# A seventh load slot, laid over dead edge columns, in the dense passes and the last layer of a graph kernel

## What was changed

`SLOTS` goes from 6 to 7. The new slot is not in `big`: eight columns of edge data (`idx_src`, `col_local`, `col_weight`, `score`, `same_flags`, and on one partition `block_at`, `whole`, `link`, `carries`) move into one tensor, `edge_mem`, and the seventh slot (slot 6) is a view of its first 4096 words, used once the sums over edges are done. In the dense passes a load `n` now goes to slot `n % 7` and waits for load `n - 7`. In the last layer five slots instead of four hold loaded rows; the two turn slots stay as they are.

```diff
-    SLOTS = 6
-    TURN_SLOTS, ROW_SLOTS = (2, 3), (4, 5, 0, 1)
+    SLOTS = 7
+    TURN_SLOTS, ROW_SLOTS = (2, 3), (4, 5, 6, 0, 1)
...
-        slot_mem, at = carve(big, 0, [SLOTS, SLOT])
+        slot_mem, at = carve(big, 0, [SLOTS - 1, SLOT])
...
-        idx_src = sb("idx_src", [P, T], I32)
-        col_local = sb("col_local", [P, T])
+        edge_cols = 4 * T + TC * P + 1 + 5 * T
+        edge_mem = sb("edge_mem", [P, max(edge_cols, SLOT)])
+        idx_src, cols_at = carve(edge_mem, 0, [T], I32)
+        col_local, cols_at = carve(edge_mem, cols_at, [T])
+        col_weight, cols_at = carve(edge_mem, cols_at, [T])
+        score, cols_at = carve(edge_mem, cols_at, [T])
+        same_flags, cols_at = carve(edge_mem, cols_at, [TC * P + 1])
+        block_at, cols_at = carve(edge_mem[0:1], cols_at, [T], I32)
+        whole, cols_at = carve(edge_mem[0:1], cols_at, [T])
+        link, cols_at = carve(edge_mem[0:1], cols_at, [T])
+        carries, cols_at = carve(edge_mem[0:1], cols_at, [2, T])
+        assert cols_at == edge_cols
+
+        def slot(n):
+
+            return edge_mem[:, 0:SLOT] if n % SLOTS == SLOTS - 1 else slot_mem[:, n % SLOTS]
...
-                            sp.dma_start(slot_mem[:, n % SLOTS, at:at + QUADS * x].rearrange("p (q x) -> p q x", q=QUADS),
+                            sp.dma_start(slot(n)[:, at:at + QUADS * x].rearrange("p (q x) -> p q x", q=QUADS),
                                          cells[:, :, 0:x]).then_inc(slot_here[n % SLOTS], 16)
...
-                    sp.dma_start(slot_mem[:, row_slot(i), 0:QUADS * x].rearrange("p (s x) -> p s x", s=QUADS),
+                    sp.dma_start(slot(row_slot(i))[:, 0:QUADS * x].rearrange("p (s x) -> p s x", s=QUADS),
                                  cells[:, :, 0:x]).then_inc(slot_here[row_slot(i)], 16)
...
-                dve.transpose(slot_mem[:, TURN_SLOTS[i % TURNS], 0:x].rearrange("p (b s c) -> p s b c", b=REGIONS[part][1], c=32),
-                              slot_mem[:, row_slot(i), 0:x].rearrange("p (s b c) -> p s b c", b=REGIONS[part][1], c=32)
+                dve.transpose(slot(TURN_SLOTS[i % TURNS])[:, 0:x].rearrange("p (b s c) -> p s b c", b=REGIONS[part][1], c=32),
+                              slot(row_slot(i))[:, 0:x].rearrange("p (s b c) -> p s b c", b=REGIONS[part][1], c=32)
                               ).then_inc(cells_turned, 1)
```

More of the change, by code:

```diff
@@ L185, in gnn_kernel @@
         upper_ring = [sb(f"upper_ring{h}", [P, H], I32) for h in range(2)]
-        col_weight = sb("col_weight", [P, T])
-        score = sb("score", [P, T])
         dup_val = sb("dup_val", [P, T + 2 * H])
@@ L195, in gnn_kernel @@
         weight_e = score
-        same_flags = sb("same_flags", [P, TC * P + 1])
         same = same_flags[:, 0:TC * P]
@@ L221, in gnn_kernel @@
         dup_scaled = sb("dup_scaled", [P, 4])
-        block_at = sb("block_at", [1, T], I32)
-        whole = sb("whole", [1, T])
-        link = sb("link", [1, T])
         needed_f = sb("needed_f", [1, 3])
@@ L284, in gnn_kernel @@
         assert at <= NB * 2 * D
-        carries = sb("carries", [1, 2, T])
         carry_cols = sb("carry_cols", [P, 2, TC])
@@ L1134, in add_part @@
                         at = j * QUADS * GT * w
-                        cells = slot_mem[:, n % SLOTS, at:at + QUADS * len(bs) * w].rearrange("p (q b c) -> p q b c", q=QUADS, c=w)
+                        cells = slot(n)[:, at:at + QUADS * len(bs) * w].rearrange("p (q b c) -> p q b c", q=QUADS, c=w)
                         for x, i in enumerate(BANKS_OF[part]):
@@ L1374, in use_slot @@
                 blocks_ = BLOCK_OF[part]
-                cells = slot_mem[:, TURN_SLOTS[i % TURNS], 0:len(blocks_) * w].rearrange("p (b x) -> p b x", x=w)
+                cells = slot(TURN_SLOTS[i % TURNS])[:, 0:len(blocks_) * w].rearrange("p (b x) -> p b x", x=w)
                 pe.wait_ge(cells_turned, i + 1)
```

## What the kernel has to compute

```python
def _propagate(x, src, dst, w, n):
    return jax.ops.segment_sum(w[:, None] * x[src], dst, num_segments=n)
...
h = jnp.maximum(_layernorm(x, axis=-1), 0.0)
x = x + _L0_gnn_ref(h, L0_gnn_weight_r, src, dst, edge_type_8)      # relations
h = jnp.maximum(_layernorm(x, axis=-1), 0.0)
x = x + _L1_gnn_ref(h, L1_gnn_W_attn, L1_gnn_b_attn, L1_gnn_w_out, src, dst)   # attention
h = jnp.maximum(_layernorm(x, axis=-1), 0.0)
x = x + _L2_gnn_ref(h, edge_index, edge_weight, ...)                # Chebyshev, K = 3: two propagations
h = jnp.maximum(_layernorm(x, axis=-1), 0.0)
x = x + _L3_gnn_ref(h, src, dst, edge_weight, L3_gnn_weight, L3_gnn_bias)      # out[dst] += w * (h @ W)[src]
```

## Baseline

| | us |
|---|---|
| time, median of 3 runs | 1961.72 (1961.63 to 1962.45) |
| profiled execution, own time | 1968.7 |
| profiled execution, span | 1966.8 |
| TensorE busy in the span | 1252.7 (64%) |
| VectorE busy in the span | 1085.4 (55%) |
| GpSimd busy in the span | 1231.2 (63%) |
| mean granted TensorE clock | 0.807 of full speed |
| 28 transposes of the last layer (L1931), busy | 96.2 |
| waits of TensorE's L1109 for loads of the matrix (big, attend_mem), whole span | 167.2 |

### One profiled run, no edit

How to read it: one execution, slowest core, us unless ns; L and a number is a source line. 1 busy time by engine, 2 the same in 40 slices (tenths; PEclk the granted TensorE clock), 3 DMA queues, 4 the chain that set the end, 5 groups by cost and what they waited for, 6 DMA issues and landing times.

```text
span 1966.8 us, 28395 instructions
## 1 busy us (share of the span) xinstructions
PE 1252.7 (64%) x7638; PEld 895.6 (46%) x7639; DVE 1085.4 (55%) x2793; ACT 235.9 (12%) x546; POOL 1231.2 (63%) x1329
## 2 busy tenths in 40 slices
PE   5455565455555447777777776999665006699688
PEld 3345555454555224444444444999621002254323
DVE  8766566566564537666666766777620000102688
ACT  3000000000000013222222321111100000001100
POOL 0677777677777877777777777777787776000000
PEclk8677767777776678888888887999787558799799
DMA  6655554545540123223322320000526006699497
GB/s 189 196 154 161 172 153 144 188 143 153 176 120 11 46 56 86 80 79 86 82 78 80 85 72 4 0 0 0 194 82 260 0 0 267 219 386 410 169 415 308
DMA packets 160997, 270.50 MB, mean 138 GB/s; under 512 B 51214, under 2 KB 107338, under 8 KB 157898
## 3 DMA queue, kind: packets, MB, share of 16 engines
q1 hardware_dynamic: 119338, 231.41, 32.7%
q0 software_dynamic: 38400, 37.91, 8.5%
q10 hardware_dynamic: 3232, 0.82, 0.2%
HBM read 213.61 MB, written 56.42 MB: 137 GB/s over the span
## 4 chain that ended last, share of the span: by engine, by line
POOL 30%; PE 28%; issue 19%; DVE 14%; DMA 7%; ACT 1%; DVEq 1%; POOLq 1%; SPq 0%; ACTq 0%
POOL pairs_by_src L788 19%; PE acc L1072 10%; POOL rings L771 9%; PE acc L1039 7%; PE acc L1109 7%; DMA rings<-relation_rows,idx_ring 5%; DVE stage_mem L1452 4%; DVE stage_mem L1449 2%; DVE big L1931 2%; DVE rings L1791 1%; DMA big<-pairs_by_src 1%; DVE rings L1440 1%; POOL fed_val L779 1%; PE acc L1082 1%; POOL fed_idx L780 1%
## 5 line engine op out<-in xcount | busy, mean ns | idle before, releaser
L1039 PE MATMUL acc<-rings 128*65 128x128 f32 x3328 | 481.5, 309 | 250.6 <-DMA rings<-relation_rows,idx_ring 247.7
L1039 PEld LDWEIGHTS acc<-rings 128*65 128x65 f32 x3328 | 420.0, 159 | 269.7 <-issue 256.5
L771 POOL DMA_INDIRECT rings<-relation_rows,idx_ring x416 | 413.7, 994 | 189.6 <-issue 126.8
L788 POOL DMA_INDIRECT pairs_by_src<-fed_val,fed_idx x416 | 423.8, 1019 | 131.8 <-issue 122.3
L771 POOL DMA_INDIRECT rings<-attention_rows,idx_ring x364 | 361.4, 993 | 118.3 <-issue 114.7
L1109 PE MATMUL acc<-big,attend_mem 128*64 128x512 f32 x700 | 175.6, 638 | 167.2 <-DMA big<-pairs_by_src 167.2
L1072 PE MATMUL acc<-Hn,rings 128*128 128x512 f32 (+2 forms) x416 | 219.4, 689 | 66.5 <-DVE rings L1440 66.0
L1072 PEld LDWEIGHTS acc<-Hn,rings 128*128 128x128 f32 x416 | 100.4, 252 | 172.2 <-issue 91.4
L1109 PEld LDWEIGHTS acc<-big,attend_mem 128*64 128x64 f32 x700 | 57.8, 146 | 263.6 <-DMA big<-pairs_by_src 177.5
L1508 DVE TENSOR_SCALAR rings<-iota_bf,col_local,score 128x256 f32<-128x256 bf16 x416 | 142.6, 412 | 41.5 <-PE acc L1039 39.9
L1484 DVE TENSOR_SCALAR rings<-iota_bf,col_local 128x256 f32<-128x256 bf16 x416 | 150.2, 361 | 0.0
(11 more groups left out here) (302 smaller groups left out, 1288.2 us busy)
## 6 DMA issues: line engine op xcount, KB each, us to landing
big<-pairs_by_src SPq DMA_DIRECT2D x54, 2048.0 KB, 13.0
pairs_by_src<-zeros SPq DMA_DIRECT2D x24, 1792.0 KB
big<-key_rows SPq DMA_DIRECT2D x52, 512.0 KB, 4.3
rings<-local_rows SPq DMA_DIRECT2D x52, 256.0 KB, 3.5
big<-pairs_by_src SPq DMA_DIRECT2D x12, 1024.0 KB, 11.2
rings<-relation_rows,idx_ring POOLq DMA_INDIRECT x416
pairs_by_src<-fed_val,fed_idx POOLq DMA_INDIRECT x416
relation_rows<-big SPq DMA_DIRECT2D x5, 1280.0 KB, 8.9
```

Source lines behind the costliest of these rows:

```text
L771: pool.indirect_dma_start(ring[h][:, u, 0:width], None, table, bass.IndirectOffsetOnAxis(ap=idx_ring[h][:, u:u + 1], axis=0),).then_inc(ga ...
L788: pool.indirect_dma_start(pairs_by_src, bass.IndirectOffsetOnAxis(ap=fed_idx[:, h, u:u + 1], axis=0), fed_val[:, h, u:u + 1], None).then_i ...
L1039: m = pe.matmul(node_sums[:, bass.ds(at[u] * P + w * P, P)], rows[h][:, u, :], onehot[h][:, u, w * P:(w + 1) * P], start=False, stop=False ...
```

## A guess before measuring

The prediction found no slot wait that sets the end: scatters hold the first pass, TensorE the second, turn slots the last layer. Gains of 0, 0 and some tenths gave 1961.72 - 0.2 = 1961.5 us, between 1957.5 and 1963.5.

## Timing with the edit

Change in run time: +3.3%.

The changed kernel takes 2028.44 us (median of 8, 2023.58 to 2031.46) against 1962.18 us (median of 8 again, 1958.77 to 1967.77): 3.3% slower, ratio 1.0333 with a 95% interval of 1.0317 to 1.0349. 1961.5 us, no change, had been predicted.

What follows compares the result with a forecast made beforehand.

Steps and rivals of the forecast that it cites:

- slower: Whole kernel: a loss if the deeper prefetch hindered the scatters or the stores of the support rows; chance 0.06.
- the strongest way to the other side: Last layer: one more load in hand takes 1 us from each of six periods, about 1955.5 us; faster by over 0.2%: 0.13.
- a hindrance of the scatters or of the stores of the support rows: Deeper prefetch getting in the way of these transfers, the only way to slower named; rated low, 0.06.
- A seventh slot frees no wait that sets the end: All passes: no TensorE or VectorE wait for want of a slot sets the end; first and second pass gain 0.
- the second dense pass: Third load of region high may come earlier, but TensorE is busy 71.64 of 72.00 us; gain 0.
- the fifth row slot: Last layer: rows land earlier but nothing waits for them, as two turn slots close each 17.08 us period; gain 0 or some tenths.
- the predicted gain of 0.2 us: Sum over first pass (0), second pass (0) and last layer (0 or some tenths): 1961.72 - 0.2 = 1961.5 us.

## Review

### Why the prediction was wrong

**The main cause.** The kernel became 66 us slower because the change put the block numbers that TensorE loads into registers at word 2177 of a shared tensor. Each load of eight words took 1.94 instead of 0.59 us. With seven unused words in front of them, and the seventh slot kept, the changed kernel took 1965.4 us beside 1964.3 us of the kernel before; with the kernel before and only this array shifted by one word it took 2030.5 us.

**The step that failed: what the change moves.** The prediction took the diff for a change of slots and summed only what a slot can do. It gave the new home of the nine arrays (nine are in the diff, not eight) no term at all, as if it made no difference where an array starts; that term measured 66 us, while slower had been given a chance of 0.06. The prediction named as the strongest way to the other side a gain in the last layer, and as the ways to a loss a hindrance of the scatters or of the stores of the support rows. The first did not come, and neither hindrance shows: from the last gather to the last scatter 487.2 us before and 483.7 us after, and from there to the end, with the stores of the support rows in it, 299.8 and 300.3 us. The loss came from none of these places.

**How 1.34 us per load become 66 us.** In the look-up loop TensorE's work is in order: at the end of a half step it loads the next eight registers, then waits for VectorE's one-hot rows, then fetches. Before, the 0.59 us load ended while VectorE was still working (one starts at 1008.1 us and ends at 1008.7, and the rows are ready at 1009.5), and the fetch started 0.04 us after the rows were ready. With 1.94 us it is the load that ends last (one from 1006.1 to 1008.0 us, with the rows ready at 1007.5 and the fetch at 1008.3), and the fetch starts 0.78 or 1.17 us after the rows. By the lists of costly groups the fetch matmuls (x416) waited 114.6 instead of 66.5 us. In these rows stand the busy time, the mean of one in ns, and the idle time before them with what ended it, first two of the kernel before and then the same two after:

```profile
L1072 PE MATMUL acc<-Hn,rings 128*128 128x512 f32 (+2 forms) x416 | 219.4, 689 | 66.5 <-DVE rings L1440 66.0 <-issue 0.5
L1080 PE MATMUL acc<-ident,stage_mem 128*64 128x128 f32 x104 | 22.8, 301 | 71.1 <-DVE stage_mem L1452 71.1
L1079 PE MATMUL acc<-Hn,rings 128*128 128x512 f32 (+2 forms) x416 | 246.8, 761 | 114.6 <-DVE rings L1447 57.6 <-issue 57.0
L1087 PE MATMUL acc<-ident,stage_mem 128*64 128x128 f32 x104 | 22.8, 301 | 64.0 <-DVE stage_mem L1459 64.0
```

That is 48.1 us. The rows of the fetch show a second part: the matmuls themselves took 246.8 instead of 219.4 us, mean 761 instead of 689 ns, 27.4 us more for the same work. The granted clock fell from 0.85 to 0.81 of full speed over the loop, that is, TensorE spent more of it at 1.2 instead of 2.4 GHz, with the longer waits ahead of its matmuls. With the seven unused words in place the clock was 0.85 again and the mean 693 ns. No run held the clock fixed, so that the clock made the matmuls longer is read from these figures and not tested. The Trainium skill, in "TensorE: Matmul & The Clock Gate", section "HAM oscillation — how this bites in real kernels", describes a kernel whose waits between groups of matmuls let the clock fall again and again; this trace agrees in direction, 0.85 to 0.81. The matmuls behind the look-up of node rows add 105.8 - 101.6 = 4.2 us, and the wait for VectorE's reduction gives back 71.1 - 64.0 = 7.1 us. Together 48.1 + 27.4 + 4.2 - 7.1 = 72.6 us; measured from its first to its last turned row the loop grew from 495.4 to 567.2 us, by 71.8. It began 3.2 us earlier, and the last gather starts 10.3 instead of 5.0 us ahead of the last turned row, so GpSimd's last gather starts 63.3 us later. Its last scatter starts 59.8 us later, and the span ends 60.3 us later. That is less than the 66 us between the medians, since the profiled execution before, 1968.7 us, lies 6.5 us above its median. Against the profiled execution of the changed kernel with seven unused words, 1961.3 us, the last gather is 64.9, the last scatter 65.0 and the end 67.7 us later.

**Which loads count.** GpSimd is the engine that paces this part: it gathers for the look-up, and only then scatters the rest of the edge weights, for some 485 us. The look-up holds the gathers back, because a ring is freed only when its rows are used; in the list of waits GpSimd's gathers wait 72.1 us for VectorE's release after the change:

```profile
POOL rings L778 <- DVEq L1792: 72.1, 32, 3.5
```

Before, this wait was 1.4 us in all. The attention layer's loop of sums over edges has as many slow loads and grew from 203 to 256 us, but it runs beside the scatters and ends some 200 us ahead of the last one. The relation layer's sums have 52 more, and its last gather starts at 606.9 us before and 603.5 after. With slow loads in these two loops of sums alone, 104 of 156, the kernel took 1959.9 us, ratio 0.9977 to the kernel before. To ask of each loop which wait ends last sorts these loads too, once they are a term.

**The steps that held.** A seventh slot frees no wait that sets the end. With it, and the block numbers on a multiple of eight words, the ratio to the kernel before is 1.0011, 0.9998 to 1.0024. In the second dense pass TensorE is busy 71.64 of 72.00 us before and after. In the last layer a group takes 17.22 us before and after, closed by the two turn slots and not by the arrival of rows, so the fifth row slot is unused lead. The padded kernel's 1965.4 us beside 1964.3 us of the kernel before agrees with the predicted gain of 0.2 us from these terms, with an interval from 0.4 us faster to 4.7 us slower; the missed term was the whole outcome.

### What to carry to other kernels

When buffers are packed into one allocation, look at where each array starts that an engine's program loads into registers, and round each piece up: in this kernel a start 0, 4 or a multiple of 8 words (of 4 bytes) from the start of the tensor was fast, and one odd-sized neighbour (here 513 words) pushed the array off it and cost 3.3%. Multiples of 16 bytes are the safe choice by these runs, which tried loads of eight words by TensorE alone. Read a diff for what it moves as well as for what it adds, and list who reads each moved array, the register loads among them, since this profile does not count those as busy: they surface only as time of issue in the chain, or in the view of their source line or tensor. Look at two sums behind a slower load, as here: the wait that it adds, and the clock, which was lower while the waits were longer.

### What the runs showed of the hardware

- A load of eight consecutive words from SBUF into TensorE's registers takes 0.59 us (median, least 0.587) when its first word lies 0, 4 or a multiple of 8 words from the start of the tensor, and 1.94 us (least 1.93) at 1 or 2 words or at word 2177. The offsets of 2 and 4 words were run once each, with 156 loads in a run. It makes no difference whether the tensor is small and its own or big and shared. An offset of 3 words, and loads of fewer or more than eight registers, were not tried.
- Per register that is 1.94 / 8 = 0.24 us off a multiple of four words, and 0.59 / 8 = 0.07 us on one. The Trainium skill, in "Runtime: NRT & Kernel Launch", section "Instruction fetch mechanics", gives about 200 ns for each register "even for bulk", for register loads that the page describes as coming from HBM. The loads of this case come from SBUF: the slow ones come near that figure, and the fast ones are at a third of it, so here the measurement decides. Why the start of the array matters stays open, since no run looks inside the load.
- With a wait of about 1 us more in each half step of some 10 us the granted TensorE clock was 0.81 instead of 0.85 in the loop, and the fetch matmuls took 27.4 us more, of the 72 us by which the loop grew.
